# One order of expert products, bx products at a unit's end, and the prologue, in a fused two-layer recurrent kernel

### What is the reference?

```python
# stage 0, x is (1, 4096, 256)
xn = layernorm(x)
s = mamba(xn)            # two layers, each:
    # xz = rmsnorm(x) @ Win.T ; xc, z = split(xz)
    # xc = silu(causal_conv4(xc) + conv_b)
    # dBC = xc @ Wx.T ; delta = softplus(dt @ Wdt.T + bdt)
    # h[t] = exp(delta*A)[t] * h[t-1] + (delta*xc*B)[t]      512 channels x 16 states
    # y = sum_n h*C + D*xc ; out = (y * silu(z)) @ Wout.T
g = silu(expert_mlp_relu(xn))     # one of 16 experts, 256 -> 512 -> 256
x = x + s * g
# stage 1
xn = layernorm(x)
s = tanh_rnn(xn)         # 32 segments of 128 steps, or exact if a check asks for it
g = silu(mlp_gelu(xn))   # each chunk of rows has its own expert, 256 -> 1024 -> 256
out = x + s * g
```

### What does the change do?

Four parts. In `slot_jobs`, for the units whose head is of layer 1 and that also have `h1` jobs, all four products of the first half stand ahead of `dbc`, and no longer two ahead and two behind. On DVE the next unit's first bx stands ahead of a unit's last two scans and no longer behind them; in the first unit the second bx stands behind the first two scans. In the prologue ACT takes the first of the four taps of each convolution straight from PSUM (DVE keeps three), and evicts the transposed rows ahead of the scaling of `xn`. In the DMA queue the second half of `brep` is loaded ahead of the first copy of delta to `dx`.

```diff
@@ slot_jobs
-    return out + h1[:2] + dbc + h1[2:4] + heads + [(("h2a", post, h), 5, 38) for h in range(2)] + h1[4:]
+    return out + h1[:4] + dbc + heads + [(("h2a", post, h), 5, 38) for h in range(2)] + h1[4:]
@@ sync
             for h in range(2):
                 load_b(0, h)
-                widen_delta(h)
+            widen_delta(0)
+            widen_delta(1)
@@ scalar
             scale_rows(p2, p3, sm[:, 5, :], sm[:, 7, :], "ln1_ok")
-            wait(act, "ln1_nb", 2)
-            scale_rows(xn[:, 0], p3, sm[:, 1, :], sm[:, 6, :], "ln1_ok")
             act.wait_ge(w_in[0], 16 * 2)
             for d in range(DT):
                 evict(("trr", 0, d))
+            wait(act, "ln1_nb", 2)
+            scale_rows(xn[:, 0], p3, sm[:, 1, :], sm[:, 6, :], "ln1_ok")
...
             def first_silu(m):
                 own = xc[:, xslot(0, m), :]
-                act.wait_ge(conv_ok, KC * (m + 1))
+                act.wait_ge(tap_ok, (KC - 1) * (m + 1))
                 act.activation(own, own, ACT.Silu).then_inc(xc_first, 1)
+            def last_tap(m):
+                act.activation(xc[:, xslot(0, m), :], bank_of(("x", 0, m)), ACT.Identity, bias=vec("conv_b", m),
+                               scale=vec("conv_w", KC * m + KC - 1)).then_inc(conv_ok, 1)
+
+            last_tap(0)
             evict(("x", 0, 0))
             load_set(SILU)
+            last_tap(1)
             evict(("x", 0, 1))
             first_silu(0)
+            last_tap(2)
             evict(("x", 0, 2))
@@ vector
                 own = xc[:, xslot(0, m), :]
-                dve.tensor_scalar(own, xc0[:, m, 0:TC], vec("conv_w", KC * m), vec("conv_b", m), ALU.mult, ALU.add).then_inc(conv_ok, 1)
-                for k in range(1, KC):
-                    dve.wait_ge(conv_ok, KC * m + k)
+                for k in range(KC - 1):
+                    if k:
+                        dve.wait_ge(tap_ok, (KC - 1) * m + k)
+                    else:
+                        dve.wait_ge(conv_ok, m + 1)
                     dve.scalar_tensor_tensor(out=own, in0=xc0[:, m, k:k + TC], scalar=vec("conv_w", KC * m + k), in1=own, op0=ALU.mult,
-                                             op1=ALU.add).then_inc(conv_ok, 1)
+                                             op1=ALU.add).then_inc(tap_ok, 1)
...
                 for p in range(NP):
-                    if p + 1 < NP:
+                    if NP * s + p + 1 < NP * NU and (s or p):
                         bx_pair(NP * s + p + 1)
                     scan(s, 2 * p)
                     scan(s, 2 * p + 1)
+                    if s == 0 and p == 0:
+                        bx_pair(1)
                     for upto in lanes:
                         upto(2 * p + 1)
                 for upto in lanes:
                     upto(NG)
-                if s + 1 < NU:
-                    bx_pair(NP * (s + 1))
```

More of the change, by code:

```diff
@@ L403, in build @@
         ln1_neg, ln2_neg = sem("ln1_neg"), sem("ln2_neg")
-        conv_ok, xc_first = sem("conv_ok"), sem("xc_first")
+        conv_ok, tap_ok, xc_first = sem("conv_ok"), sem("tap_ok"), sem("xc_first")
         late_tanh, back_hi, back_lo, back_last = sem("late_tanh"), sem("back_hi"), sem("back_lo"), sem("back_last")
@@ L1124, in hist @@
                 if unit == 1:
-                    act.wait_ge(conv_ok, (ET - 1) * KC)
+                    act.wait_ge(tap_ok, (ET - 1) * (KC - 1))
                     job_ready(act, ("cv", 0, ET - 1))
```

### What did one profiled run look like?

How to read it: one execution, slowest core, us unless ns; L and a number is a source line. 1 busy time by engine, 2 the same in 40 slices (tenths; PEclk the granted TensorE clock), 3 DMA queues, 4 the chain that set the end, 5 groups by cost and what they waited for, 6 DMA issues and landing times. The chain is left out here.

```text
span 2142.6 us, 24878 instructions
## 1 busy us (share of the span) xinstructions
PE 1801.3 (84%) x6554; PEld 866.9 (40%) x6554; DVE 1973.3 (92%) x1939; ACT 1406.1 (66%) x2166; POOL 1517.5 (71%) x1273
## 2 busy tenths in 40 slices
PE   5897868888897889889897889979897888776796
PEld 2443333434443343434344334434443344233475
DVE  4999999998999999998999999999999989999756
ACT  5767657667676767767776777767677676746431
POOL 1778787877778777776877768877778777687500
PEclk9998989999999999999999999999999998978998
DMA  5133232524336232443435242353335332144242
GB/s 181 30 84 106 79 98 67 148 76 120 91 86 178 79 113 65 120 144 87 134 82 158 70 142 69 92 167 94 109 76 169 73 81 73 36 144 134 92 162 99
DMA packets 110791, 225.47 MB, mean 105 GB/s; under 512 B 10478, under 2 KB 30702, under 8 KB 108860
## 3 DMA queue, kind: packets, MB, share of 16 engines
q1 hardware_dynamic: 110652, 223.88, 37.0%
HBM read 131.04 MB, written 25.69 MB: 73 GB/s over the span
## 5 line engine op out<-in xcount | busy, mean ns | idle before, releaser
L1467 DVE TENSOR_TENSOR_SCAN ring<-PA,carry,bx 128x512 f32<-128x512 f32 x1024 | 1261.2, 1276 | 75.5 <-ACT PA L1339 66.6
L1786 POOL TENSOR_TENSOR ring<-ring,crep 128x1024 f32<-128x1024 f32 x512 | 1208.6, 2361 | 40.9
L1339 ACT ACTIVATE PA<-dx,acol 128x512 f32<-128x512 f32 x1024 | 691.8, 687 | 474.8 <-DVE ring L1467 455.6
L1455 DVE TENSOR_TENSOR bx<-UX,brep 128x1024 f32<-128x1024 f32 x512 | 619.4, 1212 | 15.2 <-PE UX L909 12.5
L1783 POOL COPY carry<-ring 128x2 f32<-128x2 f32 x512 | 108.0, 211 | 345.7 <-DVE ring L1467 341.7
L909 PE MATMUL UX<-u,sel 128*128 128x512 f32 x512 | 279.0, 628 | 61.9 <-POOL u L1774 34.8
L921 PE MATMUL PY<-ring,gather 128*32 128x512 f32 x2048 | 268.3, 645 | 63.5 <-POOL ring L1786 63.5
L816 PE MATMUL PD<-xc,cdiag 128*128 128x512 f32 x488 | 231.8, 609 | 22.1 <-ACT xc L1241 18.2
L827 PE MATMUL PD<-w,hid 128*128 128x256 f32 x704 | 182.7, 398 | 0.0
L909 PEld LDWEIGHTS UX<-u,sel 128*128 128x128 f32 x512 | 93.6, 198 | 201.1 <-issue 158.9
L816 PE MATMUL PD<-xT,w 128*128 128x512 f32 x352 | 164.1, 600 | 10.3 <-ACT gb L1291 4.9
(11 more groups left out here) (159 smaller groups left out, 1694.6 us busy)
## 6 DMA issues: line engine op xcount, KB each, us to landing
dx<-delta SPq DMA_DIRECT2D x256, 256.0 KB, 3.7
brep<-bc_d SPq DMA_DIRECT2D x64, 256.0 KB, 3.2
crep<-bc_d SPq DMA_DIRECT2D x64, 256.0 KB, 3.1
cdiag<-in_cdiag SPq DMA_DIRECT2D x14, 1024.0 KB, 6.7
p<-in_L_attn_x SPq DMA_DIRECT2D x16, 512.0 KB, 6.4
w<-in_h1w SPq DMA_DIRECT2D x16, 512.0 KB, 5.0
w<-in_h2w SPq DMA_DIRECT2D x16, 512.0 KB, 6.1
winx<-in_winT SPq DMA_DIRECT2D x14, 512.0 KB, 4.8
```

What stands on the lines that cost most here:

```text
L1339: act.activation(PA[:, g % 3, :], dx[:, k % 3, :], ACT.Exp, scale=acol[:, layer(s), i:i + 1]).then_inc(S["a_ok"], 1)
L1455: dve.tensor_tensor(bx[:, pair % 3], UX[:, k % 2, :].unsqueeze(1).broadcast_to([P, 2, TC]), brep[:, h:h + 2, :], ALU.mult).then_inc(S["bx_ ...
L1467: dve.tensor_tensor_scan(ring[:, g % RING, :], PA[:, g % 3, :], bx[:, g // 2 % 3, g % 2, :], carry[:, layer(s), i:i + 1], ALU.mult, ALU.ad ...
L1786: pool.tensor_tensor(ring[:, g:g + 2, :], ring[:, g:g + 2, :], crep[:, h:h + 2, :], ALU.mult).then_inc(S["mul"], 1)
```

### How fast was the old version?

| | |
|---|---|
| median of three runs | 2143.48 us |
| profiled execution, its own time | 2144.36 us |
| span of the profile | 2142.6 us |
| granted TensorE clock, mean | 0.936 |
| DVE busy | 1973.3 us (92%) |
| PE busy | 1801.3 us (84%) |
| POOL busy | 1517.5 us (71%) |
| ACT busy | 1406.1 us (66%) |
| scans on DVE (L1467) | 1024 x 1276 ns, 75.5 us idle just before them, 66.6 us of it ended by ACT's PA (L1339) |
| bx on DVE (L1455) | 512 x 1212 ns, 15.2 us idle before them, 12.5 us of it ended by PE's UX |

### What was predicted before the run?

The prediction took DVE, busy for 92% of the span, to bound the units. It summed 12 (middle) + 7 + 1 (unit ends) + 2 (prologue) = 22 us, so 2121.5 us, with a range of 2111 to 2133 us.

### Did it help?

Change in run time: -1.4%.

The changed kernel took 2116.35 us, the median of four runs (2115.69 to 2117.97), against 2143.86 us before (four runs, 2142.7 to 2153.29): a ratio of 0.9863, 95% interval 0.9835 to 0.9892. The spans of the two profiles are 2115.0 and 2142.6 us, 27.6 us apart.

A forecast was written before the change was run, and what follows sets the result against it.

The forecast's parts named there:

- the prologue: Start of kernel: the first scan's 2.48 us wait for brep goes and PE starts about 1 us sooner; 2 us in all.
- the middle of the unit: Units 3, 5, 7, 9, 11, 13: DVE's 3.43 us loss falls to about 1.4; 2 us gained each, 12 us.
- some steps sooner, away from the softplus: Mid-unit, six units: with four products ahead of dbc, the gelu burst leaves the softplus on ACT; 2 us each.
- The unit's end: One bx (1.17 us) falls into DVE's 2.45 us decay wait: 7 us in six units, about 1 at the first.
- unit 0's own waits: First unit: part of the prologue's gain may be lost in its waits; 2 us in all.
- The rival: Later dbc pushes second gelu over unit's end; six units lose some 5 us more each: 2152 us; slower by over 0.5%: 0.03.

### Why was the prediction right, and which steps were not?

The forecast was 2121.5 us, with a range of 2111 to 2133; the kernel took 2116.35 us, 27.5 us less than the 2143.86 before. Direction and main mechanism held; the sum was 5.5 us short, the prologue in it was too high, the reason given for the middle of the unit was too loose, and about 5 us of the gain had no term.

**The main cause is the room on ScalarE between the gelu burst and the softplus of the next unit's delta.** A table load, gelu over 2048 columns and a second load (together the burst) hold ACT for 4.5 us (971.55 to 976.07 us in the changed kernel), and two softplus take 4.6 us (979.02 to 983.61). DVE lives meanwhile on three buffers of decays. Before, the first softplus and the burst stood back to back and only one decay came ahead of the second softplus, and DVE lost 3.4 us in each of six units. With the order of products changed there are four decays between burst and softplus, and it loses 1.1 to 1.5 us. The new order of products alone took the span from 2142.6 to 2122.8 us, 14.1 of these 19.8 us in the middle of the six units. Taking the room away again with the products in their new place, by a later gelu, brought the loss per unit from 1.1 to 2.8 us with two decays left and to 4.2 us with one, and the spans to 2134.9 and 2139.9 us. So it is the room, and not the products' place on TensorE, that makes the loss in the middle of the unit.

- *The middle of the unit, forecast at 2 us in each of six units, 12 us.* The loss that remains had been estimated at 1.4 us and is 1.05 to 1.47 us in the whole change: 13.3 us gained. The 1.4 us were an estimate between nothing and 2.45, so that they came out is partly luck. The reason given, a burst "some steps sooner, away from the softplus", was too loose. With the burst one step sooner and the old product order the kernel took 2145.05 us against 2143.39, no gain, and DVE lost 3.35 us in unit 5: being apart isn't enough, the buffers must be filled again in between.
- *The unit's end, forecast at 7 us in six units and 1 us at the first, 8 us.* The next unit's first bx, made inside DVE's wait for a decay and not behind it, costs nothing. The waits at seven ends fell by 9.2 us in the whole change (in unit 7 from 2.45 to 0.81 us). Alone, the new place of bx shortened them by 6.1 us and took the span from 2142.6 to 2132.4 us. In two of the six units (9 and 13) the wait had been 1.57 us and not 2.45, which the forecast had taken for all from unit 7. The order of the products has a share in it that the forecast left out: alone it brought these six waits to 1.93 to 1.95 us, 0.5 down in four units and 0.4 up in those two.
- *The prologue, forecast at 2 us: the step that failed.* It took the 2.48 us wait for brep, the second bx's input, as gone. But the first scan then waited 2.02 us for its decay: ACT's first decay began at 42.77 us and at 42.73 before, now held for 0.70 us by the copy of delta to dx. The scan starts 2.34 us sooner only because one bx now comes behind it; where both kernels have done the same work, the lead is 1.21 us (48.12 and 49.33 us). At 84 us 0.22 us are left. On the way TensorE ran two products of the first unit in 2.04 us where it had taken 1.10, at a granted clock of 0.52 and not 1.00. ACT waited 1.63 us for the result, and the scaling of the next chunk's rows began only 0.31 us sooner (74.45 and 74.76). TensorE's transposes of these rows stand ahead of the product that makes UX, and DVE waited 4.75 us for UX instead of 3.86. With the prologue alone TensorE had the full clock there, and a lead of 0.6 us was not lost (0.85 us at 83 us). Its time, 2144.22 us against 2145.55 (ratio 0.999, 0.9975 to 1.0006), can't tell 0 from 2 us; it is the traces that show 0.2 to 0.85 us. The forecast named "unit 0's own waits" as the risk, but neither the decay nor the bx that still had to be made.
- *What the sum left out.* The product order alone took 19.8 us off by the spans, of which its waits in the middle and at the end of the units explain 14.1 and 1.3; the order of bx alone took 10.2, of which 6.1 are explained. Shorter waits of DVE for TensorE are 1.9 and 2.8 us of the rest; they come and go with TensorE's clock (below), and no term was made for them. Both orders together make 27.3 us by the spans. How much of the rest is chance is open: executions of the kernel before took from 2137.5 to 2153.3 us.
- *The rival*, that dbc later would push the second gelu over the unit's end and lose 5 us more per unit (2152 us), did not happen: with the product order alone the kernel took 2123.76 us. The second gelu did come one decay later in the unit, with one scan instead of two behind the wait, but not over its end; the wait went from 2.44 to 1.93 us in four of the six units and from 1.57 to 1.95 in two.

On the price of the burst: the trace has each table load at 1.28 us. The Trainium skill, page "ScalarE: Activation LUTs", section "What ACT_TABLE_LOAD costs", gives about 1283 ns for the load, and the trace agrees. It adds about 1380 ns of drain for each switch; here the load began at 971.55 us, when the decay ahead of it had ended at 971.54, and gelu began 0.02 us behind the load, so no such time is exposed at this switch, and the measurement decides.

### What carries over to other kernels?

An engine that feeds the critical one through a few buffers can be held up once at little cost, about as long as these last (here, with the new order of products alone, a burst of 4.5 us over three buffers cost 0.6 to 0.7 us in the middle of a unit, though 1.9 us at its end, and why there more was not tried); what costs is a second block before they are full again, so count the feeds between blocks and not whether the blocks touch. Work that the critical engine must do anyway, and that doesn't need the late input, belongs into its known waits. Measure a lead won in a prologue where both kernels have done the same work: a first scan that starts sooner may have left work behind it.

### What did the runs show of the hardware that was not expected?

The same products in the same order cost very different times by the granted clock. In the kernel before, early in units 4 and 8, TensorE waits 2.74 and 2.75 us for ACT and then runs the same eight instructions, by its timeline:

```profile
564.36 6.74 PE L816 MATMUL PD<-xrT,winz 128*128 128x512 f32 x8 [2.74 <-ACT zs L1230]
...
1062.78 3.67 PE L816 MATMUL PD<-xrT,winz 128*128 128x512 f32 x8 [2.75 <-ACT zs L1230]
```

and by stretches, for each place the 10 us ahead of the wait and the products themselves (length, busy time of PE, PEld, DVE, ACT, POOL, granted clock, DMA share, GB/s):

```profile
551.60:561.60 10.00, 9.74 (x33) 5.69 (x31) 10.00 (x10) 5.69 (x11) 9.68 (x10) 1.00 0.13 46
564.40:571.00 6.60, 6.60 (x9) 2.75 (x10) 5.58 (x5) 2.78 (x5) 5.43 (x5) 0.54 0.26 52
...
1050.00:1060.00 10.00, 9.74 (x33) 5.71 (x31) 10.00 (x10) 5.69 (x11) 9.68 (x10) 1.00 0.13 46
1062.80:1066.40 3.60, 3.60 (x9) 1.69 (x10) 3.60 (x4) 2.81 (x5) 3.40 (x3) 1.00 0.49 104
```

TensorE had been equally busy (9.74 of 10 us) at full clock ahead of both, and had stood idle equally long. At the first place the granted clock was then 0.54, so nearly all of the stretch ran at the lower of the two levels (1.2 and not 2.4 GHz), and DVE lost 2.0 us for UX and 0.4 for PY; at the second it stayed at 1.00, and DVE lost nothing for either. The same place in the even units cost 0, 0.65 or 2.0 us in different units and kernels. The Trainium skill, page "TensorE: Matmul & The Clock Gate", section "What's actually happening", says that the clock follows how busy the engine has been, in windows that run free of the kernel, so that the moment of the change varies. The rows agree: the same work and the same wait were followed by one stretch at the lower clock and one at full. It reached the start of the kernel too: with the product order alone, whose prologue is the old one, the first bx started at 42.48 us instead of 41.00, and unit 0 was 1.26 us later at its wait for PY (85.39 and 84.13); the granted clock between 36 and 42 us was 0.78 there and 1.00 in the kernel before. So a microsecond or two between the spans of two of these kernels says nothing by itself.
